# Attention scores from two float32r parts, held twice in two 64-row groups

**Trace summary.** One profiled execution on the slowest core, in us unless ns is written; L12 is line 12 of the kernel. 1 busy time (PEld: TensorE's weight loads), 2 busy tenths in 40 slices (PEclk: granted clock), 3 DMA queues, 4 the chain that ended last, 5 costly groups with the idle time before them and its releaser, 6 DMA issues.

```text
span 980.6 us, 15187 instructions
## 1 busy us (share of the span) xinstructions
PE 878.5 (90%) x4693; PEld 319.0 (33%) x4693; DVE 769.9 (79%) x996; ACT 645.1 (66%) x1193; POOL 206.9 (21%) x169
## 2 busy tenths in 40 slices
PE   4999999999999999998999999999999999688222
PEld 2552232333322332332233323233333223466011
DVE  6896888888868888887787888888888821968977
ACT  4346777777767777776777777777777787204065
POOL 4279040734070700000000000000000001600455
PEclk9798999999999999999999999999999999879655
DMA  9743010101010101000001001010000000000002
GB/s 285 234 162 130 1 34 2 34 2 33 7 30 2 33 3 32 13 22 20 17 6 28 21 14 26 10 31 4 2 1 2 1 2 1 0 1 1 0 1 86
DMA packets 15236, 32.61 MB, mean 33 GB/s; under 512 B 3990, under 2 KB 9654, under 8 KB 14774
## 3 DMA queue, kind: packets, MB, share of 16 engines
q1 hardware_dynamic: 14870, 31.49, 10.4%
q10 hardware_dynamic: 288, 0.11, 0.0%
HBM read 22.20 MB, written 8.39 MB: 31 GB/s over the span
## 4 chain that ended last, share of the span: by engine, by line
PE 81%; DVE 12%; ACT 2%; issue 2%; POOL 2%; DMA 1%; DVEq 0%; ACTq 0%; POOLq 0%
PE ps L393 26%; PE ps L403 26%; PE ps L376 22%; PE ps L366 2%; POOL t L754 2%; DVE t L1251 1%; DVE t L1001 1%; PE ps L411 1%; DVE t L1138 1%; DVE t L1071 1%; ACT t L649 1%; DMA t<-t 1%; DVE t L1357 0%; ACT t L601 0%; DVE t L1336 0%
## 5 line engine op out<-in xcount | busy, mean ns | idle before, releaser
L1001 DVE TENSOR_REDUCE t<-ps 128x1 f32<-128x1024 f32 x512 | 604.0, 1219 | 141.2 <-PE ps L376 140.8
L649 ACT ACTIVATE t<-ps 128x512 f32<-128x512 f32 x1024 | 552.8, 595 | 188.9 <-PE ps L393 188.4
L393 PE MATMUL ps<-t,t 99*128 99x512 bf16 x1024 | 319.8, 387 | 8.7 <-issue 6.4
L376 PE MATMUL ps<-t,t 96*128 96x512 bf16 x1024 | 272.1, 384 | 7.5 <-DMA t<-t 4.2
L403 PE MATMUL ps<-t,t 128*32 128x512 f32 x2048 | 274.5, 608 | 0.6 <-ACT t L649 0.6
L754 POOL TENSOR_TENSOR t<-t,t 128x256 f32<-128x256 f32 (+7 forms) x57 | 84.0, 1486 | 665.5 <-DVE t L1027 635.4
L393 PEld LDWEIGHTS ps<-t,t 99*128 99x128 bf16 x1024 | 80.8, 97 | 342.4 <-ACT t L649 302.6
L376 PEld LDWEIGHTS ps<-t,t 96*128 96x128 bf16 x1024 | 97.6, 98 | 130.8 <-DVE t L1001 15.0
L754 POOL TENSOR_TENSOR t<-t 128x512 f32<-128x512 f32 (+4 forms) x52 | 86.0, 1657 | 60.3 <-DVE t L1138 53.3
L403 PEld LDWEIGHTS ps<-t,t 128*32 128x32 f32 x2048 | 40.3, 108 | 64.1 <-issue 62.2
L573 PE MATMUL ps<-t,t 128*128 128x128 bf16 x32 | 4.1, 310 | 40.7 <-ACT t L731 40.7
(11 more groups left out here) (173 smaller groups left out, 414.9 us busy)
## 6 DMA issues: line engine op xcount, KB each, us to landing
t<-q_parts SPq DMA_DIRECT2D x90, 64.0 KB
q_parts<-t SPq DMA_DIRECT2D x6, 512.0 KB, 4.3
k_parts<-t SPq DMA_DIRECT2D x6, 512.0 KB, 5.1
t<-k_parts SPq DMA_DIRECT2D x15, 192.0 KB
t<-x SPq DMA_DIRECT2D x4, 512.0 KB, 6.5
t<-k_parts SPq DMA_DIRECT2D x15, 128.0 KB
layer_out<-t SPq DMA_DIRECT2D x7, 256.0 KB, 2.2
t<-tab_fwd SPq DMA_DIRECT2D x1, 1728.0 KB, 7.1
```

The costliest lines, as they stand in the source:

```text
L376: last = pe.matmul(mx_ps[half][:, n, :], q_ring[b][0:ROWS, tile * P:(tile + 1) * P], k_ring[b][0:ROWS, k0:k0 + CHUNK], start=True, stop=True)
L393: pe.matmul(ex_bank(c, wide), k_ring[b][0:KROWS, j * P:(j + 1) * P], q_ring[b][0:KROWS, c * CHUNK:(c + 1) * CHUNK], start=True, stop=True) ...
L649: act.activation(probs[4 * (n % 2) + r][:, :], ex_bank(r, wide), ACT.Exp).then_inc(S("probs_ready"), 1)
L1001: dve.tensor_reduce(mx[:, g // UNITS % 2, g % UNITS, half:half + 1], mx_ps[half], AX.XY, ALU.max).then_inc(S("mx_free"), 1)
```

**Old kernel.**

| | us |
|---|---|
| time, median of 3 runs | 986.09 (984.46 to 986.12) |
| span of the profiled execution, first to last instruction | 980.6 |
| TensorE (PE) busy | 878.5 (90%) |
| VectorE (DVE) busy | 769.9 (79%) |
| ScalarE (ACT) busy | 645.1 (66%) |
| GpSimd (POOL) busy | 206.9 (21%) |
| share of the chain that ended last: PE, DVE, ACT | 81%, 12%, 2% |
| exponents, values and maxima matmuls (L393, L403, L376) in that chain | 26%, 26%, 22% |

**Computes.**

```python
x = inputs.reshape(B, T, NUM_HEADS, HEAD_DIM).transpose(0, 2, 1, 3)
q = x * rotation_params[None, :, None, :]
k = x * entangle_params[None, :, None, :]
v = x
scale = 1.0 / np.sqrt(HEAD_DIM).astype(np.float32)
attn_scores = jnp.einsum('bhid,bhjd->bhij', q, k) * scale
attn_weights = jax.nn.softmax(attn_scores, axis=-1)
out = jnp.einsum('bhij,bhjd->bhid', attn_weights, v)
...
x = _layernorm(x + _L0_attn_ref(x, ...), axis=-1)
```

**Change tried.** q and k are split into two float32 parts instead of three bf16 parts: the high part rounded to float32r by ScalarE, and the rest. Three products of parts give 48 rows, 50 with the maxima. The 48 or 50 rows are held twice, at partitions 0 and 64, and consecutive matmuls of a pair read one copy each. The ring has three slots instead of four, its loop runs over six heads instead of four, and twelve loads of 16 rows (8 KB each row) fill a slot instead of nine loads. The maxima are split into two parts and transposed in float32. Renamed counts (96 to 64 for the stores, RING to BODY in the loops) are left out below.

```diff
-ROWS = 6 * DH
-KROWS = ROWS + 3
-RING = 4
-LOOPS = 3
+ROWS = 3 * DH
+KROWS = ROWS + 2
+GROUP = 64
+RING = 3
+BODY = 6
+LOOPS = 2
...
-K_PARTS = [(0, 3, 0), (48, 2, 0), (80, 1, 0)]
-Q_PARTS = [(0, 1, 0), (16, 1, 0), (32, 1, 0), (48, 1, 1), (64, 1, 1), (80, 1, 2)]
-LOADS = len(K_PARTS) + len(Q_PARTS)
+K_PARTS = [(0, 0), (16, 1), (32, 0)]
+Q_PARTS = [(0, 0), (16, 0), (32, 1)]
+LOADS = 2 * (len(K_PARTS) + len(Q_PARTS))
...
-    parts = [sb(O_SP + 8 * KB * n, [P, CT, L], BF16) for n in range(6)]
-    full = [sb(O_FR + 8 * KB * n, [P, L]) for n in range(2)]
+    O_FULL, O_HIGH = (O_SP, O_FR), (O_SP + 16 * KB, O_P)
+    full = [[sb(O_FULL[c] + 8 * KB * n, [P, L]) for n in range(2)] for c in range(CT)]
+    high_r = [[sb(O_HIGH[c] + 8 * KB * n, [P, L], F32R) for n in range(2)] for c in range(CT)]
+    high = [[t[:, :].bitcast(F32) for t in ts] for ts in high_r]
...
-    o_ring = [O_KQ, O_KQ + 8 * KB, O_KQ + 16 * KB, O_Y]
-    k_ring = [sb(o, [P, L], BF16) for o in o_ring]
-    q_ring = [sb(o + 4 * KB, [P, L], BF16) for o in o_ring]
+    k_ring = [sb(o, [P, L], F32R) for o in (O_KQ, O_KQ + 16 * KB, O_RING)]
+    q_ring = [sb(o, [P, L], F32R) for o in (O_KQ + 8 * KB, O_Y, O_RING + 8 * KB)]
...
-    ks = nc.dram_tensor("k_parts", [3, D, L], BF16, kind="Internal").ap()
-    qs = nc.dram_tensor("q_parts", [3, D, L], BF16, kind="Internal").ap()
+    mt_ps = [ps[:, 6 + n, 384:512] for n in range(2)]
+
+
+    ks = nc.dram_tensor("k_parts", [2, D, L], F32, kind="Internal").ap()
+    qs = nc.dram_tensor("q_parts", [2, D, L], F32, kind="Internal").ap()
...
-        for r, n, m in K_PARTS:
-            sp.dma_start(k_ring[b][r:r + DH * n, :], ks[m:m + n, bass.ds(h * DH, DH), :]).then_inc(kq_loaded[b], 16)
-        for r, n, m in Q_PARTS:
-            sp.dma_start(q_ring[b][r:r + DH * n, :], qs[m:m + n, bass.ds(h * DH, DH), :]).then_inc(kq_loaded[b], 16)
+        for r in (0, GROUP):
+            for o, m in K_PARTS:
+                sp.dma_start(k_ring[b][r + o:r + o + DH, :].bitcast(F32), ks[m, bass.ds(h * DH, DH), :])\
+                  .then_inc(kq_loaded[b], 16)
+            for o, m in Q_PARTS:
+                sp.dma_start(q_ring[b][r + o:r + o + DH, :].bitcast(F32), qs[m, bass.ds(h * DH, DH), :])\
+                  .then_inc(kq_loaded[b], 16)
 
     def rows(sp, b, h):
 
         sp.wait_ge(S("mT_copied"), h + 1)
-        sp.dma_start(q_ring[b][ROWS:KROWS, :].rearrange("p (t i) -> p t i", i=P), mT[:, :]).then_inc(m_rows[b], 16)
+        for r in (0, GROUP):
+            sp.dma_start(q_ring[b][r + ROWS:r + KROWS, :].bitcast(F32).rearrange("p (t i) -> p t i", i=P), mT[:, :])\
+              .then_inc(m_rows[b], 16)
...
+        def send_first(ring, parts, m, tile):
+
+            for r in (0, GROUP):
+                for o, part in parts:
+                    if part == m:
+                        sp.dma_start(ring[0][r + o:r + o + DH, :].bitcast(F32), tile[0:DH, :]).then_inc(S("first_loaded"), 16)
+
+        sp.wait_ge(S("high_ready"), 3)
+        send_first(q_ring, Q_PARTS, 0, high[0][0])
+        sp.wait_ge(S("high_ready"), 4)
+        sp.wait_ge(S("k_ones_first"), 1)
+        send_first(k_ring, K_PARTS, 0, high[0][1])
+        sp.wait_ge(S("low_ready"), 3)
+        send_first(q_ring, Q_PARTS, 1, full[0][0])
+        sp.wait_ge(S("low_ready"), 4)
+        send_first(k_ring, K_PARTS, 1, full[0][1])
...
+        sp.wait_ge(parts_out[0], 64)
+        sp.wait_ge(S("k_ones"), 2)
         load(sp, 1, 1)
         load(sp, 2, 2)
-        sp.wait_ge(S("full_ready"), 6)
-        load(sp, 3, 3)
-        sp.wait_ge(S("part3_late"), 2)
+        sp.wait_ge(S("low_late"), 2)
         send_parts(1)
         rows(sp, 0, 0)
-        sp.wait_ge(parts_out[1], 96)
+        sp.wait_ge(parts_out[1], 64)
 
...
             pe.wait_ge(S("mx_free"), use + 1)
             for n in range(2):
-                k0 = half * 1024 + n * CHUNK
-                last = pe.matmul(mx_ps[half][:, n, :], q_ring[b][0:ROWS, tile * P:(tile + 1) * P],
-                                 k_ring[b][0:ROWS, k0:k0 + CHUNK], start=True, stop=True)
+                k0, r = half * 1024 + n * CHUNK, slice(n * GROUP, n * GROUP + ROWS)
+                last = pe.matmul(mx_ps[half][:, n, :], q_ring[b][r, tile * P:(tile + 1) * P],
+                                 k_ring[b][r, k0:k0 + CHUNK], start=True, stop=True)
             last.then_inc(S("mx_ready"), 1)
 
         def turn_maxima(h, bank):
             pe.wait_ge(S("split_ready"), h + 1)
-            pe.transpose(mt_ps[bank], msplit[:, :, :].rearrange("p m t -> p (m t)"), identb[:, :])\
+            pe.transpose(mt_ps[bank], msplit[:, :, :].rearrange("p m t -> p (m t)"), ident[:, :])\
               .then_inc(S("mT_ready"), 1)
...
-            pe.matmul(ex_bank(c, wide), k_ring[b][0:KROWS, j * P:(j + 1) * P],
-                      q_ring[b][0:KROWS, c * CHUNK:(c + 1) * CHUNK], start=True, stop=True).then_inc(S("scores_ready"), 1)
+            r = slice(c % 2 * GROUP, c % 2 * GROUP + KROWS)
+            pe.matmul(ex_bank(c, wide), k_ring[b][r, j * P:(j + 1) * P],
+                      q_ring[b][r, c * CHUNK:(c + 1) * CHUNK], start=True, stop=True).then_inc(S("scores_ready"), 1)
...
-        def part(m, n):
+        def take_high(n):
 
             kq, c, r = PIECES[n]
-            if m == 0:
-                act.wait_ge(S("full_ready"), n + 1)
-            elif n < 4:
-                act.wait_ge(S("rest_ready"), n + 1)
-            else:
-                act.wait_ge(S("rest_late"), n - 3)
-            act.activation(parts[3 * kq + m][:, c, r], full[kq][:, r], ACT.Copy).then_inc(S(f"part{m + 1}_ready"), 1)
-
-        for m in range(2):
-            for n in range(4):
-                part(m, n)
+            act.wait_ge(S("full_ready"), n + 1)
+            act.activation(high_r[c][kq][:, r], full[c][kq][:, r], ACT.Copy).then_inc(S("high_ready"), 1)
+
+        for n in range(4):
+            take_high(n)
...
-            act.activation(mT[:, :], mt_ps[bank][0:3 * NT, :], ACT.Copy).then_inc(S("mT_copied"), 1)
+            act.activation(mT[:, :], mt_ps[bank][0:2 * NT, :], ACT.Copy).then_inc(S("mT_copied"), 1)
 
         for t in range(NCT):
-            if t in (3, 5):
-                part((t - 3) // 2, 4)
-                part((t - 3) // 2, 5)
+            if t == 3:
+                take_high(4)
+                take_high(5)
...
-        for n in (0, 2):
-            r = PIECES[n][2]
-            pool.wait_ge(S("part2_ready"), n + 1)
-            tt(parts[2][:, 0, r], full[0][:, r], parts[1][:, 0, r], ALU.subtract).then_inc(S("part3_q"), 1)
-        pool.wait_ge(S("part3_q"), 2)
-        link(pool.memset(k_ring[2][ROWS:KROWS, :], 1.0))
-        pool.sem_inc(S("k_ones"), 1)
+        for b in (1, 2):
+            pool.memset(k_ring[b][:, :].bitcast(F32), 1.0).then_inc(S("k_ones"), 1)
...
             kq, c, r = PIECES[n]
-            pool.wait_ge(S("part1_ready"), n + 1)
-            tt(full[kq][:, r], full[kq][:, r], parts[3 * kq][:, c, r], ALU.subtract).then_inc(S("rest_late"), 1)
-        for n in (4, 5):
-            kq, c, r = PIECES[n]
-            pool.wait_ge(S("rest_late"), n - 3)
-            pool.wait_ge(S("part2_ready"), n + 1)
-            tt(parts[3 * kq + 2][:, c, r], full[kq][:, r], parts[3 * kq + 1][:, c, r], ALU.subtract)\
-                .then_inc(S("part3_late"), 1)
+            pool.wait_ge(S("high_ready"), n + 1)
+            tt(full[c][kq][:, r], full[c][kq][:, r], high[c][kq][:, r], ALU.subtract).then_inc(S("low_late"), 1)
...
-        dve.memset(msplit[:, 3:8, :], 0.0)
-        for b in range(2):
-            dve.memset(k_ring[b][ROWS:KROWS, :], 1.0).then_inc(S("k_ones"), 1)
+        dve.memset(msplit[:, 2:8, :], 0.0)
+        dve.memset(k_ring[0][:, :].bitcast(F32), 1.0).then_inc(S("k_ones_first"), 1)
...
         for n in range(4):
-            kq, _, r = PIECES[n]
-            dve.wait_ge(S("part1_ready"), n + 1)
+            kq, c, r = PIECES[n]
+            dve.wait_ge(S("high_ready"), n + 1)
             dve.wait_ge(S("full_ready"), n + 1)
-            dve.tensor_tensor(full[kq][:, r], full[kq][:, r], parts[3 * kq][:, 0, r], ALU.subtract)\
-               .then_inc(S("rest_ready"), 1)
-        for n in (1, 3):
-            r = PIECES[n][2]
-            dve.wait_ge(S("part2_ready"), n + 1)
-            dve.wait_ge(S("rest_ready"), n + 1)
-            dve.tensor_tensor(parts[5][:, 0, r], full[1][:, r], parts[4][:, 0, r], ALU.subtract).then_inc(S("part3_k"), 1)
+            dve.tensor_tensor(full[c][kq][:, r], full[c][kq][:, r], high[c][kq][:, r], ALU.subtract)\
+               .then_inc(S("low_ready"), 1)
...
                 then(dve.tensor_reduce(negm[:, :], mx[:, parity, :, :], AX.X, ALU.max, negate=True), 1)
                 if not first:
                     dve.wait_ge(S("mT_ready"), h)
-                then(dve.tensor_copy(msplit[:, 0, :], negm[:, :]), 2)
-                dve.tensor_tensor(mrest[:, :], negm[:, :], msplit[:, 0, :], ALU.subtract).then_inc(S("split_chain"), 1)
```

(105 more changed lines are left out.)

**Outcome.** New time over old: 1.0586, so slower.

The kernel after takes 1,051.78 us in the median of its four executions (1,039.58 to 1,059.62), the kernel before 985.28 us. The ratio is 1.0586, 95% interval 1.0545 to 1.0626: slower by 5.9%. The ratio leaves out the two executions above 1,058 us, in which TensorE had a lower mean clock (0.91 of full speed in place of 0.93 and 0.94); the profiled one is not among them.

What follows compares the result with a forecast made beforehand. VectorE was to become the limit at about 2.55 us per step: 236 x 0.33 = 78 us, plus 5 for maxima ahead and 3 at the start, 986 - 86 = 900; 905 predicted for costlier handovers, range 872 to 985.

Steps and rivals of the forecast that it cites:

- TensorE sets the pace: Attention loop: 2.88 us of back-to-back matmuls set the step; halving 1.89 us of score matmuls leaves TensorE some 1.95 us.
- the pairs overlap and float32r streams at about the pace of bf16: Score matmuls: two in different array halves run at once, at bf16 pace, so four pairs take about half of 1.89 us.
- the gain: Score matmuls of a loop step: as four overlapping pairs, the eight take about half of their 1.89 us.
- the other side: Score matmuls: 192 ns weight loads stop pairs overlapping, adding some 0.05 us to each of eight; about 1,075 us; slower 0.19.
- Handovers between the engines that stay visible: Attention loop: waits between engines on top of VectorE's 2.36 us, giving about 2.55 us per step.
- The start: Before the first maxima at 22.78 us: a shorter splitting gives back some 3 us.
- the maxima ahead of the loop: Maxima that run ahead, shared with the context projections: perhaps 5 us given back.
- a head's loads fit into the three slots: Ring of three: doubled loads should fit into the some 12 steps between a slot's release and its use.

**Why the prediction was wrong.**

The prediction was 905 us (872 to 985, slower with a chance of 0.19); the kernel takes 1,051.78 us in place of 985.28, ratio 1.0586 (1.0545 to 1.0626).

**The main cause.** The step of the attention loop is set by a ring of waits and not by the amount of matmuls, and the change lengthens the ring. The exponents matmuls 0 to 3 of a step share two PSUM banks, and ScalarE's exps 0 to 3 free them in turn. The ring: exp 2 frees one bank, for exponents 0 of the next step; exp 3, half a microsecond later, frees the other, and exponents 1 waits for it; the values stand behind exponents 1 in TensorE's order, and the next exponents 2 behind the values; then exp 2 again. Two weight loads stand bare in it, that of exponents 1 and that of exponents 2, each released by a wait or held until the matmuls ahead are through, and each grew from 97 ns in bf16 to 183 in float32r. The step grew from 2.88 to 3.09 us, both at the full clock, and a head from 47.0 to 50.1 us; over 15 heads that is 46 us of the 62.5 us by which the profiled span grew. With the exponents alone reading the same rows as bf16, loads back at 93 ns, the step was 2.90 us and the kernel took 996.31 us.

**The step that failed: "TensorE sets the pace" read as an amount of work.** The prediction took the 2.88 us of matmuls that lay back to back in the chain of waits as the work of a step, and concluded that halving the score matmuls would bring TensorE to 1.95 us and the step down to VectorE's 2.36 us, 2.55 with handovers. The rows do add up to 2.88. But a ring of waits of the same 2.88 us set the step: with half of the maxima left out of the kernel before, 0.43 us of matmuls fewer per step, its steps stayed at 2.88 us and the kernel took 972.5 us, not 885. The ring could be added up from the trace of before: 0.65 for exp 2 and its handover, 0.49 until exp 3 has ended, 0.32 for exponents 1, 0.99 for the values, 0.43 from the load of exponents 2 to exp 2, in all 2.88 us.

The matmuls alone were worth less than that. Queued bf16 matmuls start 0.215 us apart, so eight of them and 1.00 us for the values make 2.72 us, an estimate from these starts. The rest was in the timeline of before: exponents 1 (405.33) starts 0.26 us after exponents 0 and the values 0.32 us after exponents 1, and its weight load was released by ScalarE.

```profile
405.07 0.65 PE L393 MATMUL ps<-t,t 99*128 99x512 bf16 x2
405.33 0.10 PEld L393 LDWEIGHTS ps<-t,t 99*128 99x128 bf16 x1 [0.37 <-ACT t L649]
...
405.65 1.06 PE L403 MATMUL ps<-t,t 128*32 128x512 f32 x8
```

A matmul's record is 0.38 us long and overlaps the next, so the engine looked busy across that wait, and a chain followed back through it showed only matmuls.

**Right: the pairs overlap and float32r streams at about the pace of bf16.** Two matmuls of a pair start 3 ns apart and a queued pair 0.23 to 0.24 us after the last, against 0.215 us for each bf16 matmul. The four maxima matmuls shrank as forecast, but they now fill the time in which TensorE would wait for exp 2. Of the exponents only the pair 2 and 3 overlaps: the banks of 0 and 1 come free one exp apart, and that pair takes 0.98 us of the chain. And the ring runs from exponents 2 to exp 2 without exponents 3, so the overlap of that pair shortens nothing in it either. So one half of the gain was off the path, a quarter could not be had, and the last quarter was off the path too.

**Half right: the other side.** The strongest way to slower was seen in the wide weight load, with 1,075 us as its time, but as a load that keeps pairs from overlapping, eight times a step. That 1,075 lies near the measured time is in part luck. The load does cost, 183 to 190 ns; it keeps no queued pair apart, and it costs in the ring, twice a step, some 0.1 us each. The Trainium skill (TensorE: Matmul & The Clock Gate, Part 2, Weight-path perf modes — Fast Weight Load (FWL) and DoubleRow) says that the fast way of loading 128 columns is not taken for FP32 inputs. The trace agrees for float32 (192 ns for 128 columns) and bf16 (97 ns, and 93 when read with a step of two elements); the page does not name float32r, which at 183 ns loads nearly as slowly as float32 here.

**The handovers were priced and not added up.** "Handovers between the engines that stay visible" got 0.19 us a step over VectorE's 2.36 us (2.55 forecast). The step is 0.73 us over it (3.09 measured), because it consists of the latencies of the ring, in which VectorE does not stand at all.

**The smaller terms.** The start was to give back 3 us and the maxima ahead of the loop 5 us. In place of that the first maxima began 7.9 us later and the first values 11.0 us later. The twelve first loads doubled in bytes; issued by two engines in place of one, the eleventh landed at 28.33 us in place of 28.46, so the issuing engine is not the limit (the first maxima came at 32.1 in place of 30.7 us there, behind a store that was moved ahead of the last load). The pace of the landings, about 1.3 us a load in place of mostly 0.3 to 0.7, is the likely limit, argued from the traces only. The first head took 54.2 us where others took 50.1, with steps of 4.55 us at half clock; the last head, where each of the four exponents has a bank of its own, took 31.8 in place of 29.4 us. That a head's loads fit into the three slots held: in the loop TensorE waited for none of the loads of q and k. It waited 8.6 us in all, twelve times for some 0.7 us at the end of a head, for the rows with the maxima, which are now sent twice.

**What shows it from the other side.** With half of the maxima left out of the kernel after and a PSUM bank for each of the four exponents, which were then issued ahead of the values, the usual step was 2.16 us in the mean and the kernel took 846.24 us; the same work with two banks took 3.08 to 3.10 us a step wherever the clock was full. How much of that the banks give and how much the order was not tried apart.

**What to carry to other kernels.**

Before taking work off an engine that looks busy throughout, add up its matmuls by the distance at which queued ones start, not by the length of their records, and add up the ring of waits behind it: from a buffer's release through each engine, in program order, back to its next release, with weight loads and handovers. If the ring is as long as the step, less work on the engine gives nothing, and a longer latency, even of 0.1 us at a point where the engine must wait, costs its full length each time round. Two matmuls that could overlap do so only when both are released: here two banks that another engine freed in turn gave no pair.

**What was not expected of the hardware.**

TensorE ran for long stretches at the lower of its two clocks while it was hardly ever idle. In the kernel after with both matmuls of a pair on one copy of 48 or 50 rows, the granted clock fell to 0.50 (1.2 GHz) at 21.2 us, when TensorE had had nothing to do since 18.9 us, and rose again only at 1,570.9 us, as the attention loop ended; of the 1,390 us from 110 to 1,500 TensorE was busy 1,388.36. The kernel after itself fell at the same place, at 21.5 us, and was back at the full clock (2.4 GHz) at 42.0.

The kernel after with half of its maxima left out stayed at 0.50 from 84.6 to 241.6 us. It had been busy 2.53 of the 4 us before the fall and all of the 6.6 us before the rise; at the low clock it was busy 133.29 of 140 us, and it then ran at 1.00 with less, 121.60 of 140 us. Its four executions took 1,087 to 1,393 us with mean clocks of 0.866 to 0.556. The unchanged kernel after spreads over 20 us as well (1,039.58 to 1,059.62; before 984.2 to 986.12); its profiled execution had 17 us at the half clock around its first values (86.4 to 103.4 us). Why the low clock lasts so long in the one and ends in the other, no run tells.
